# Neighbour mean gathered from rows already multiplied by W2, the rows behind it made in four groups, and the expert rows loaded without a ring

## The diff under test

The table now holds normalised rows already multiplied by W2: in the stage of the picks each row is transposed (PE), copied (ACT), multiplied (PE), copied to `t_rows` (ACT) and then written. Behind the gathers a node tile needs one VectorE instruction, x + sum / count, and the statistics, the roots and the token rows of layer 1 are made in four groups of 4, 6, 7 and 8 tiles, group by group on VectorE. The picks have a place for all 25 tiles, so that every load is issued without waiting; in the last stage the token rows have places of their own too, and the output writes are issued behind all loads. The diff, cut to its core:

```diff
-        m.picked = arena.take(PICKS, 2, D)
-        m.y = arena.take(YS, D)
+        m.picked = arena.take(NT, 2, D)
+        if layer == 1:
+            arena.used = 0
+            m.y = arena.take(NT, D)
 ...
-        s = j % PICKS
-        engine.wait_ge(picked_landed[s], picked_landed_from[s] + 16 * slot_count(layer, j, PICKS))
+
+        s = j // 2
+        engine.wait_ge(picked_landed[s], picked_landed_from[s] + 16 * len(PAIRS[s]) * (1 if layer == 0 else 3))
 ...
-        if j >= PICKS:
-            q.wait_ge(pair_added, layer * NT + j - PICKS + 1)
         rows = pair_rows[layer][1:SPARE_ROWS, :].rearrange("(k t p) d -> t p k d", k=2, p=P)
-        q.dma_start(m.picked[0:n, j % PICKS, :, :], rows[j, 0:n, :, :]).then_inc(picked_landed[j % PICKS], 16)
+        q.dma_start(m.picked[0:n, j, :, :], rows[j, 0:n, :, :]).then_inc(picked_landed[j // 2], 16)
 ...
-            ln_root(a, LN_GRAPH)
-            tokens_scalar(a, 1, range(NT))
+            for n, nodes in enumerate(NODES):
+                part = rstd[:, nodes[0]:nodes[-1] + 1]
+                a.wait_ge(var_ready, LN_GRAPH + n + 1)
+                a.activation(part, part, ACT.Sqrt).then_inc(root_ready, 1)
+                tokens_scalar(a, 1, nodes)
 ...
-        done = 0
-        for j in range(NT + 1):
-            if j < NT:
+        for n in range(NGR + 2):
+            rows = table_scalar(a, GROUPS[n - 2]) if layer == 0 and n >= 2 else iter(())
+            for j in GROUPS[n] if n < NGR else ():
                 wait_picked(a, layer, j)
-                rows = m.picked[:, j % PICKS, :, :]
+                pair = m.picked[:, j, :, :]
                 for k in range(2):
-                    o = a.activation(rows[:, k, :], rows[:, k, :], ACT.Copy, scale=m.pair_w[:, k, j:j + 1])
+                    o = a.activation(pair[:, k, :], pair[:, k, :], ACT.Copy, scale=m.pair_w[:, k, j:j + 1])
                 o.then_inc(pair_scaled, 1)
-            while done < NGR and (j > GROUPS[done][-1] or j == NT):
-                part = rstd[:, GROUPS[done][0]:GROUPS[done][-1] + 1]
-                a.wait_ge(var_ready, first + done + 1)
+                next(rows, None)
+            for _ in rows:
+                pass
+            if n < NGR:
+                part = rstd[:, GROUPS[n][0]:GROUPS[n][-1] + 1]
+                a.wait_ge(var_ready, first + n + 1)
                 a.activation(part, part, ACT.Sqrt).then_inc(root_ready, 1)
-                done += 1
 ...
-            ln_stats(v, LN_GRAPH, lambda j: v.wait_ge(x_graph, x_graph_value[j]))
-            v.wait_ge(x_graph, 3 * NT)
-            for i in range(NT):
-                if i >= 4:
-                    v.wait_ge(token_turned, 2 * (NT + i - 3))
-                    v.wait_ge(token_landed[i % 4], 16 * slot_count(1, i - 4, 4))
-                ln_row(v, m.tok[:, i % 4, :], i).then_inc(token_row, 1)
+            rows = iter(())
+            for n in range(NNG):
+                mean_nodes_vector(v, n, rows)
+                rows = token_rows_vector(v, 1, n)
+            for _ in rows:
+                pass
 ...
+        for j in range(NT):
+            pairs_sync(q, 0, j)
         for n, name in ((0, "L1_gnn_b1"), (1, "L1_gnn_b2")):
-            q.dma_start(b12[:, n, :], dr[name].partition_broadcast(P)).then_inc(mean_w_landed, 16)
-        for i in range(NT + 2 * PICKS):
-            if i < NT:
-                pairs_sync(q, 0, i)
-            if i >= 2 * PICKS:
-                j = i - 2 * PICKS
-                n = rows_of(j)
-                q.wait_ge(norm_row, j + 1)
-                q.dma_start(norm_table[j * P:j * P + n, :], n_rows[0:n, j % NR, :]).then_inc(norm_landed[j % 4], 16)
+            q.dma_start(b12[:, n, :], dr[name].partition_broadcast(P)).then_inc(mean_b_landed, 16)
+        for j in range(NT):
+            n = rows_of(j)
+            q.wait_ge(table_kept, j + 1)
+            q.dma_start(norm_table[j * P:j * P + n, :], t_rows[0:n, j % 4, :]).then_inc(norm_landed[j % 4], 16)
 ...
+    def mean_turned_scalar(a, j):
+        a.wait_ge(turned_psum, 2 * (j + 1))
+        if j >= 2:
+            a.wait_ge(own_psum, j - 1)
+        a.activation(n_T[:, j % 2, :], bank[j % 2][:, 0:K * P], ACT.Copy).then_inc(turned_T, 1)
+
+    def table_scalar(a, nodes):
+
+        for j in range(nodes[0], nodes[-1] + 2):
+            if j <= nodes[-1]:
+                mean_turned_scalar(a, j)
+            if j > nodes[0]:
+                i = j - 1
+                a.wait_ge(own_psum, i + 1)
+                if i >= 4:
+                    wait_table_written(a, i - 4)
+                a.activation(t_rows[:, i % 4, :], bank[2 + i % 2][:, 0:D], ACT.Copy).then_inc(table_kept, 1)
+            yield
 ...
-        which = j // NT
+        which = 1 if j < NT else 0
         p.wait_ge(turned_T, j + 1)
-        if j >= 2:
-            p.wait_ge(x_graph, product_value(j - 2))
+        if 2 <= j < NT + 2:
+            p.wait_ge(table_kept, j - 1)
+        elif j >= NT + 2:
+            p.wait_ge(x_graph, 2 * (j - 2 - NT) + 1)
 ...
+        for j in range(NT + 1):
+            if j < NT:
+                p.wait_ge(norm_row, j + 1)
+                turn_mean_tensor(p, j, n_rows[:, j % 4, :])
+            if j:
+                product_tensor(p, j - 1)
 ...
-                turn_mean_tensor(p, NT + i - 1, means[:, (i - 1) % 4, :])
-            if i >= 2:
-                product_tensor(p, NT + i - 2)
 ...
+            if n == 1:
+                mean_weights_vector(v)
             if n:
                 group_root(v, 0, n - 1)
                 for j in GROUPS[n - 1]:
-                    if j >= NR:
-                        v.wait_ge(norm_landed[j % 4], 16 * slot_count(0, j - NR, 4))
-                    ln_row(v, n_rows[:, j % NR, :], j).then_inc(norm_row, 1)
+                    if j >= 4:
+                        v.wait_ge(turned_psum, 2 * (j - 3))
+                    ln_row(v, n_rows[:, j % 4, :], j).then_inc(norm_row, 1)
 ...
-        for i in range(NT + 2):
-            if i < NT:
-                if i >= 4:
-                    v.wait_ge(turned_psum, 2 * (NT + i - 3))
-                v.tensor_scalar(means[:, i % 4, :], sums[:, i, 0:D], r_cnt[:, i:i + 1], None,
-                                ALU.mult).then_inc(mean_row, 1)
-            if i >= 2:
-                j = i - 2
-                v.wait_ge(own_psum, NT + j + 1)
-                v.wait_ge(x_graph, 2 * j + 2)
-                v.tensor_tensor(x[:, j, :], x[:, j, :], bank[2 + (NT + j) % 2][:, 0:D],
-                                ALU.add).then_inc(x_graph, 1)
+    def mean_nodes_vector(v, n, rows):
+
+        nodes = NODES[n]
+        for j in nodes:
+            v.wait_ge(x_graph, 2 * j + 2)
+            v.scalar_tensor_tensor(x[:, j, :], sums[:, j, 0:D], r_cnt[:, j:j + 1], x[:, j, :], ALU.mult,
+                                   ALU.add).then_inc(x_graph, 1)
+            if j > nodes[0]:
+                v.wait_ge(x_graph, x_graph_value[j - 1])
+                vo(v.bn_stats(stats[:, j - 1, :], x[:, j - 1, :]))
+                next(rows, None)
+                next(rows, None)
+        for _ in rows:
+            pass
+        v.wait_ge(x_graph, x_graph_value[nodes[-1]])
+        vo(v.bn_stats(stats[:, nodes[-1], :], x[:, nodes[-1], :]))
+        group_variances(v, nodes)
 ...
-    OUT_BEHIND = YS - 2
+    Y_AHEAD = 8
 
     def last_sync(q):
         m = spaces[1]
         q.wait_ge(second_psum, qi(1, NTILES[1] - 1))
-        for j in range(NT + OUT_BEHIND):
+        for j in range(NT + Y_AHEAD):
             if j < NT:
                 n = rows_of(j)
-                if j >= 4:
-                    q.wait_ge(y_landed[j % 4], y_value(j - 4))
-                if j >= YS:
-                    q.wait_ge(y_free, j - YS + 1)
-                q.dma_start(m.y[0:n, j % YS, :], token_rows[1][j * P:j * P + n, :]).then_inc(y_landed[j % 4], 16)
-                pairs_sync(q, 1, j)
-            if j >= OUT_BEHIND:
-                i = j - OUT_BEHIND
-                n = rows_of(i)
-                q.wait_ge(y_free, i + 1)
-                q.dma_start(out[i * P:i * P + n, :], x[0:n, i, :]).then_inc(out_landed, 16)
```

More of the change, by code:

```diff
@@ L116, in build @@
     FB = 6
-    PICKS, OUTS, BEHIND, YS, NR = 6, 4, 7, 20, 4
+    OUTS, BEHIND = 4, 7
     GROUPS = [range(0, 6), range(6, 12), range(12, 17), range(17, 21), range(21, 24), range(24, NT)]
@@ L425, in build @@
     LN_GRAPH = LN_PICKS + NGR
-    LN_LAST = LN_GRAPH + 1
+    LN_LAST = LN_GRAPH + NNG
     def ln_stats(v, use, tile_ready):
@@ L987, in nodes_vector, with group_variances @@
             vo(v.bn_stats(stats[:, j, :], x[:, j, :]))
+        group_variances(v, nodes)
+    def group_variances(v, nodes):
         vo.wait()
@@ L991, in nodes_vector, with token_rows_vector @@
         vo.wait()
-        part = slice(nodes[0], last + 1)
+        part = slice(nodes[0], nodes[-1] + 1)
         v.tensor_scalar(rstd[:, part], mean_var[:, part, 1], EPS, None, ALU.add).then_inc(var_ready, 1)
-    def token_rows_vector(v, n):
```

(134 more changed lines are left out.)

1 line of the change is left out of this document (removed).

## What the kernel has to compute

```python
def _L1_gnn_ref(x, W1, b1, W2, b2, edge_index):
    dst = edge_index[0]; nbr = edge_index[1]; n = x.shape[0]
    agg = jax.ops.segment_sum(x[nbr], dst, num_segments=n)
    cnt = jax.ops.segment_sum(jnp.ones((nbr.shape[0],), x.dtype), dst, num_segments=n)
    mean = agg / jnp.maximum(cnt, 1.0)[:, None]
    return x @ W1.T + b1 + mean @ W2.T + b2

def _L1_ffn_ref(x, gate_w, gate_b, w1, b1, w2, b2, gamma, beta):
    gate_logits = x @ gate_w + gate_b
    topk_vals, topk_idx = jax.lax.top_k(gate_logits, 2)
    ...                                   # relu(x @ w1 + b1) @ w2 + b2 of the two experts, weighted
    y = x + moe
    return (y - mean(y)) / sqrt(var(y) + EPS) * gamma + beta

x = x + gat(_layernorm(x), src, dst)
x = x + _L0_ffn_ref(_layernorm(x))
x = x + _L1_gnn_ref(_layernorm(x), ..., edge_index)
x = x + _L1_ffn_ref(_layernorm(x))
```

## The kernel as it stood

| what | before |
|---|---|
| median of three executions | 3011.72 us (3011.45 to 3018.01) |
| the profiled execution, its own time | 3023.38 us |
| its span in the profile | 3022.1 us |

### Profiler output for the unedited kernel

One profiled execution on the slowest core, in us unless ns is written; L12 is line 12 of the kernel. 1 busy time (PEld: TensorE's weight loads), 2 busy tenths in 40 slices (PEclk: granted clock), 3 DMA queues, 4 the chain that ended last, 5 costly groups with the idle time before them and its releaser, 6 DMA issues.

```text
span 3022.1 us, 39670 instructions
## 1 busy us (share of the span) xinstructions
PE 2173.5 (72%) x10562; PEld 1723.5 (57%) x10562; DVE 1742.8 (58%) x4161; ACT 1107.1 (37%) x2947; POOL 2004.9 (66%) x1998
## 2 busy tenths in 40 slices
PE   5377767774777777788999888916666655749990
PEld 3255555553555555577889788804444443649980
DVE  6768988784677777873322222254554444563337
ACT  1486556652656665533233222330000000213333
POOL 2777767723777777777777777637777777027655
PEclk9677877787777777888999999957887767759995
DMA  5454455533555555314311111158333333312225
GB/s 129 123 134 129 126 119 135 134 93 99 134 131 135 135 132 132 93 50 133 112 31 33 33 33 32 38 154 264 102 104 102 103 102 99 102 54 72 73 64 168
DMA packets 211595, 315.02 MB, mean 104 GB/s; under 512 B 65825, under 2 KB 157044, under 8 KB 211092
## 3 DMA queue, kind: packets, MB, share of 16 engines
q0 software_dynamic: 84048, 198.89, 24.7%
q1 hardware_dynamic: 126342, 113.20, 12.9%
q10 hardware_dynamic: 990, 0.41, 0.1%
HBM read 276.44 MB, written 36.29 MB: 103 GB/s over the span
## 4 chain that ended last, share of the span: by engine, by line
PE 25%; POOL 17%; issue 6%; DVE 5%; DMA 5%; ACT 1%; SPq 0%; DVEq 0%; POOLq 0%
POOL arena L2192 8%; PE bank L1796 6%; PE bank L1913 6%; POOL sorted_places L1337 6%; PE bank L2250 3%; PE bank L1864 3%; PE bank L1877 3%; DMA arena<-norm_table,arena 3%; POOL arena L1636 1%; POOL pair_rows L1643 1%; PE bank L1824 1%; PE bank L2217 1%; DMA arena<-pair_rows 1%; PE bank L1899 1%; PE bank L1816 1%
## 5 line engine op out<-in xcount | busy, mean ns | idle before, releaser
L682 POOL DMA_INDIRECT arena<-table,arena x830 | 808.8, 974 | 351.8 <-issue 236.4
L820 PE MATMUL bank<-arena 128*128 128x264 f32 x1660 | 609.9, 515 | 180.8 <-DVE arena L1059 111.5
L820 PEld LDWEIGHTS bank<-arena 128*128 128x128 f32 x1660 | 381.8, 249 | 292.0 <-issue 85.7
L1337 POOL DMA_INDIRECT sorted_places<-edge_value,edge_place x391 | 426.8, 1092 | 119.2 <-issue 119.2
L2192 POOL DMA_INDIRECT arena<-norm_table,arena x415 | 405.9, 978 | 138.1 <-issue 116.1
L2250 PE MATMUL bank<-arena 128*128 128x258 f32 x830 | 303.0, 528 | 149.2 <-DMA arena<-norm_table,arena 145.6
L1719 ACT ACTIVATE arena<-bank,arena 128x128 f32<-128x128 f32 x704 | 200.8, 369 | 420.1 <-PE bank L1796 420.1
L2250 PEld LDWEIGHTS bank<-arena 128*128 128x128 f32 x830 | 206.4, 260 | 234.8 <-DMA arena<-norm_table,arena 190.1
L1796 PE MATMUL bank<-arena 128*128 128x128 f32 x2816 | 336.6, 276 | 0.2 <-DVE arena L2120 0.2
L2345 DVE TENSOR_TENSOR arena<-arena,bank 128x258 f32 x415 | 175.9, 424 | 274.1 <-PE bank L2250 248.9
L1059 DVE TENSOR_TENSOR arena<-arena,bank 128x264 f32 x830 | 312.9, 422 | 27.0 <-PE bank L820 23.0
(11 more groups left out here) (320 smaller groups left out, 3121.0 us busy)
## 6 DMA issues: line engine op xcount, KB each, us to landing
arena<-local_rows SPq DMA_DIRECT2D x206, 128.0 KB, 3.2
arena<-in_L_ffn_w SPq DMA_DIRECT2D x32, 512.0 KB, 10.1
arena<-table,arena POOLq DMA_INDIRECT x830, 2.9
arena<-pair_rows SPq DMA_DIRECT2D x48, 256.0 KB, 4.2
arena<-in_L_ffn_W1p SPq DMA_DIRECT2D x8, 1024.0 KB, 12.2
arena<-in_L_ffn_W2p SPq DMA_DIRECT2D x8, 1024.0 KB, 12.4
arena<-norm_table,arena POOLq DMA_INDIRECT x415, 2.8
table<-arena SPq DMA_DIRECT2D x48, 132.0 KB, 2.3
```

The lines of the kernel that those rows point to most:

```text
L682: g_.indirect_dma_start(out=ring[:, c % (RING * G), :], out_offset=None, in_=tables[layer], in_offset=bass.IndirectOffsetOnAxis(ap=item_sr ...
L820: p.matmul(bank[SUM_BANKS[i % 4]][:, 0:ROW], sum_hot[:, (g % 3) * G + k, :], ring[:, i % (RING * G), :], start=True, stop=True).then_inc(s ...
L1337: g.indirect_dma_start(out=sorted_places, out_offset=bass.IndirectOffsetOnAxis(ap=edge_at[0:n, c:c + 1], axis=0), in_=edge_value[0:n, c:c ...
```

## Measured

The kernel now needs 0.69% less time.

| | before | after |
|---|---|---|
| median of six executions, us | 3011.59 | 2991.64 |
| range, us | 3009.70 to 3018.01 | 2989.47 to 2999.44 |
| ratio, 95% interval | | 0.9931 (0.9917 to 0.9944) |
| profiled execution, its own time, us | 3023.38 | 2990.94 |
| its span, us | 3022.1 | 2989.6 |

A forecast was written before the change was run, and what follows sets the result against it. The gathers, issued one behind the other by GpSimd, were taken to fix the middle. Around them -22 + 3 - 5 = -24 us gave 2988 us, 8 in 10 between 2975 and 3003 us.

The forecast's parts named there:

- Behind the gathers, 22 us won: From the last sum through the router products: 71 us before, ending at about 2631 us after the change, 22 us won.
- the 6 us: Behind the gathers: first token rows queue behind 4 MB of expert weights, which may hold VectorE for 6 us.
- 33 + 10 us: Behind the gathers: 33 us of VectorE's updates, statistics, rows and variances, then 10 us of TensorE for the last eight rows.
- Ahead of the gathers, the table 3 us later: Before the gathers: pick waits (32.5 us idle) go, copies, variance waits and an end chain come; table about 3 us later.
- ScalarE's 50 copies, 19 us: Before the gathers: 50 more ScalarE copies of 0.384 us, 19 us, beside 21.5 us of scaling.
- The way that was named as the strongest to the other side: Table rows held by the new chain and queued writes, first gather 35 us later: 3020 us; slower by over 0.3%: 0.04.
- The last stage, 5 us won: Last stage: a late pick cost some 5 us near 2986 us; loading all at once should win 5 us.
- The gathers, unchanged: The middle: GpSimd issues the gathers one behind the other; the change leaves their number and size alone.

## Looking back

### Why the prediction came true in its sum, and where its terms were off

The changed kernel took 2991.6 us (before: 3011.6 us); 2988 us was predicted, and the direction was right. The main cause of the 20 us is overlap, not less work. Loading all expert rows at once won 9.7 us in the profiles and 7.8 us timed (with that alone kept, the first gather came 59.4 us after the last expert row of layer 0, before 68.3 us). Making update, statistics and token rows in four groups won 9.7 us in the profiles and 9.6 us timed (with the groups alone taken out, the stretch from the last sum to the ranking took 52.4 us instead of 43.1 us). Moving the product with W2, the largest part of the diff, only moved its time: 18.8 us less behind the gathers, 16.8 us more ahead of them, 0.9 us won in sum (3.3 us timed, which is not clear of nothing). The three were taken out in one order only.

That the sum came within 4 us is partly luck. Its three terms were -22, +3 and -5 us; measured were -28.1, +9.8 and +0.1 us, and the gathers, left out of the sum, gave -1.9 us. Errors of 6 us to the one side and of 7 and 5 us to the other, and the 2 us of the gathers, left 4 us.

*Behind the gathers, 22 us won.* The prediction added 33 us of VectorE's work, 10 us in which TensorE works off the last eight rows, and 6 us in which token rows are held behind 4 MB of expert weights. The mechanism was right, the size 6 us short: 28.1 us were won, since the stretch fell from 71.2 to 43.1 us. Two terms were mis-sized by 3 us each. First, the 6 us. VectorE stood still twice for a token row's write, 2.66 and 2.52 us, but only the first stop was on the path. In the last group TensorE started at 2609.78 us and worked eight tiles, 1.18 us each (0.51 us of transposes and 0.67 us of products), without a gap while VectorE stood still. In time order, first of the changed kernel:

```profile
2592.27 0.74 DVE L446 TENSOR_SCALAR arena<-x_nodes,ln_mean_var,ln_rstd 128x256 f32<-128x256 f32 x2 [2.66 <-DMA token_rows<-arena]
...
2609.31 1.38 DVE L446 TENSOR_SCALAR arena<-x_nodes,ln_mean_var,ln_rstd 128x256 f32<-128x256 f32 x4
2613.22 1.38 DVE L446 TENSOR_SCALAR arena<-x_nodes,ln_mean_var,ln_rstd 128x256 f32<-128x256 f32 x4 [2.52 <-DMA token_rows<-arena]
```

With the weights loaded behind the token rows:

```profile
2606.66 1.38 DVE L446 TENSOR_SCALAR arena<-x_nodes,ln_mean_var,ln_rstd 128x256 f32<-128x256 f32 x4
```

With those loads issued later the stretch took 40.4 us, 2.6 us less. In the kernel with no token rows loaded ahead in the last stage, whose code is the same here, the first stop took 3.92 us and the stretch 44.3 us: each time 40.4 us and the first stop. Second, those 40.4 us are 3 us less than the 33 + 10 us. The eight last rows, 8 x 0.41 us, stood in the sum twice, in VectorE's 33 us and in the time in which TensorE works them off. From the last sum to the first of them VectorE took 29.5 us, and from there to the ranking it was 10.9 us.

*Ahead of the gathers, the table 3 us later.* This was the step that failed: 9.8 us were lost (68.3 to 78.0 us from the last expert row to the first gather; three other kernels with the same code up to there took 75.6 to 77.1 us). That loads at once would cut the waits for picks held (32.5 to 15.0 us of ScalarE's idle time), and that alone brought the first gather 8.9 us forward. But the product was priced by ScalarE's 50 copies, 19 us, to be laid into that idle time. It cost 16.8 us against the kernel that has it behind the gathers, and 18.1 us against the one that leaves it out. ScalarE also waited 17.8 us for products that it had to copy, and it works in order: its program puts the copies of an earlier group's tiles between the scalings of a later group's picks, so that picks were scaled behind a product that was not ready. All 25 loads of picks were issued by 1978 us, and from 1976 us on ScalarE never waited for one. Its timeline in the changed kernel:

```profile
1998.92 0.38 ACT L2226 ACTIVATE arena<-bank 128x256 f32<-128x256 f32 x1 [3.58 <-PE bank L2248]
1999.20 0.20 ACT L1761 ACTIVATE ln_rstd<-ln_rstd 128x5 f32<-128x5 f32 x1
1999.29 0.89 ACT L1753 ACTIVATE arena<-arena 128x256 f32<-128x256 f32 x2
...
2018.71 0.89 ACT L1753 ACTIVATE arena<-arena 128x256 f32<-128x256 f32 x2
```

With the product behind the gathers, where the last expert row is formed 4.2 us later:

```profile
1998.02 3.28 ACT L1750 ACTIVATE arena<-arena 128x256 f32<-128x256 f32 x8
...
2011.27 0.89 ACT L1750 ACTIVATE arena<-arena 128x256 f32<-128x256 f32 x2
```

L1753 and L1750 are the scaling, L2226 the copy of a product. The last pick is scaled 61.2 us after the last expert row in the one and 49.5 us in the other, so 11.6 of the 18.6 us between their first gathers were lost before the last tiles. The other 7.0 us lie behind that point: each of the last tiles goes transpose, copy, product, copy, one engine after the other, with no scaling left to fill in, and by the chain of waits the last five products start 1.1 to 1.7 us apart. Whether another order in ScalarE's program would win the first part back was not tried. The way that was named as the strongest to the other side was a first gather 35 us later, with tiles held by this chain at 2 us each and by writes queued behind 6.4 MB of picks. Its chain is what happened, at 1.7 us a tile (25 copies of products start between 1989.49 and 2030.40 us) and at a quarter of the size. Its queued writes are not: the table writes took 1.7 us in the median.

*The last stage, 5 us won.* The prediction counted on the end of a late wait for a pick. The stage took 78.6 us before and 78.7 us after. The late pick near the end did go. But VectorE's first addition came 11.4 us after the last expert row instead of 7.8 us, and from there to the end it took 67.3 instead of 70.8 us. ScalarE's first instructions and SyncE's issues show why, first of the kernel before, then of the changed one (timeline: start, length, engine and line):

```profile
2946.64 0.37 SPq L1616 DMA_DIRECT2D arena<-pair_rows  x1
...
2949.46 0.91 ACT L1743 ACTIVATE arena<-arena 128x256 f32<-128x256 f32 x2 [9.02 <-DMA arena<-pair_rows]
```

```profile
2910.41 4.26 SPq L2421 DMA_DIRECT2D arena<-token_rows  x9
...
2915.39 0.37 SPq L1623 DMA_DIRECT2D arena<-pair_rows  x1
...
2920.51 1.70 ACT L1753 ACTIVATE arena<-arena 128x256 f32<-128x256 f32 x4 [12.65 <-DMA arena<-pair_rows]
```

The first pick is issued 4.5 us after the last expert row instead of 3.2 us. It waits for the last scatter, the write of the last expert rows, and that took 3.7 us to land instead of 2.4 us with nine loads of token rows issued beside it and not one. With none of them ahead the scatter again took 2.4 us, the first addition came 1.2 us earlier and the stage was 0.5 us shorter. Then ScalarE starts with four instructions instead of two, as one semaphore now covers two tiles, and had to wait for a second pick. That this makes the rest was read from the timeline and not tried.

*The gathers, unchanged.* 542.6 us before, 540.7 us after, with 415 issues in both: this held, within the 2 us by which the stretch varies between kernels with the same gathers (540.4 to 542.9 us).

### What to carry to other kernels

Work that is moved out of one exposed stretch into another that is exposed as well is still paid. Before moving it, follow one tile through the engines of the new place. Count the chain of its hops at the end of the stage, and what will now wait behind those hops in an engine's program, and not only the busy time that it adds to one engine. When the work of two engines is added up, count the last group's rows once, and take a stop of one engine into the sum only where the other has nothing left to do. What paid here was letting two engines with unchanged work run side by side: update, statistics and rows by groups instead of as whole passes, and loads with a place of their own, so that none waits for a place to come free. A semaphore that covers two transfers can hold the first work of a stage for the second one; here that was read from a timeline only.

### What the runs showed of the hardware

**VectorE stood still while GpSimd set memory.** The first instruction on the sorted places took 0.54 us in the kernel before, where it ran when GpSimd's memset was over. In the changed kernel it starts inside the memset and takes 5.34 us, ending 0.3 us behind it:

```profile
1960.10 5.49 POOL L1660 MEMSET arena<- 128x6450 f32 x1
1960.55 5.34 DVE L2317 TENSOR_SCALAR arena<-arena 128x415 f32<-128x415 f32 x1 [1.68 <-DMA arena<-sorted_places]
```

The Trainium skill's page "SBUF — State Buffer", section "SBUF: two separate sides", says that VectorE, when its instruction uses two ports, and GpSimd contend for a shared pair of ports under an exclusive lock: whichever starts first has it for the whole instruction, and the other blocks fully. This trace agrees in the order and the length: the memset started 0.45 us earlier, and the 5.34 us end just behind it. Whether this VectorE instruction used two ports no run shows. GpSimd had the first sum of picks ready at 1967.5 us and VectorE took it up at 1969.2 us, so what it can have cost here is at most 1.7 us.

**TensorE's granted clock stayed at 0.50 (1.2 GHz) through the router's products, though TensorE was busy for 18.6 of 20 us** (2600 to 2620 us). In the table's products from 2003 to 2031 us, with 21.8 of 28 us busy, it was 0.99 (2.4 GHz). The same transpose took 439 ns in the first and 280 ns in the second:

```profile
2003.00:2031.00 28.00, 21.82 (x107) 16.57 (x105) 12.68 (x44) 16.61 (x52) 4.35 (x6) 0.99 0.25 85
2577.00:2600.00 23.00, 11.76 (x57) 11.08 (x56) 19.81 (x72) 4.36 (x13) 0.00 (x0) 0.57 0.73 240
2600.00:2620.00 20.00, 18.62 (x94) 18.52 (x94) 11.09 (x40) 6.74 (x17) 0.00 (x0) 0.50 0.28 95
```

TensorE had been busy for 11.8 of the 23 us before 2600 us, and for 13.7 of the 17 us before 2003 us, where the granted clock was 0.70 in the mean. The two stretches differ in more than that, and what kept the clock at 0.50 here is open. What would bring the clock back within this stretch was not tried.
